# Attention stacks of four rows a dimension on alternate partitions, and padding written two transfers a pair

## What was changed

A stack now has four rows for each dimension: both parts of the query by both parts of the key, so the product low by low is added too. The key stack holds both heads of a pair on 128 partitions, once; the query stack has one copy for each head of the pair, zero in the other head's 64 partitions. The columns of the weights `wq`, `wk` and of their biases are ordered ahead of the launch so that four pairs of one dimension lie side by side in DRAM. A half is still six transfers: four for the query, each on 32 alternate partitions, and two for the key, each on 64. The padding begins with 8 transfers, and then two follow each pair of heads until all 64 are issued.

```diff
-STACK = 3 * HD
 STACK_DMAS = 16 * 6
-HALF = NH // 2
-FILLS = (6, 14, 6, 14, 6, 12, 6)
+HALF = PAIRS // 2
+FIRST_FILLS, STEP_FILLS = 8, 2
...
-    parts = nc.dram_tensor("parts", [2, 2, NH, HD, SEQ], fp32, kind="Internal").ap()
+    parts = nc.dram_tensor("parts", [2, 2, DC, P, SEQ], fp32, kind="Internal").ap()
...
-            qs, ks = (esb(n, [P, NH, SEQ], fp32r) for n in ("q_stack", "k_stack"))
+            qs = esb("q_stack", [P, 2, PAIRS, SEQ], fp32r)
+            ks = esb("k_stack", [P, PAIRS, SEQ], fp32r)
...
-                    sp.dma_start(parts[i].rearrange("v (c h) d t -> (h d) v c t", c=DC),
+                    sp.dma_start(parts[i].rearrange("v c p t -> p v c t"),
                                  qkp[i][:, :, :].bitcast(fp32).rearrange("p v (c t) -> p v c t", c=DC)).then_inc(qk_out[i], 16)
 
             def stacks(b, half):
 
                 held( s0_done, unit(b - 1, (half + 1) * PAIRS // 2))
-                heads = slice(half * HALF, (half + 1) * HALF)
-                for i, (dst, vs) in enumerate(((qs, (0, 1, 0)), (ks, (0, 0, 1)))):
-                    held( qk_out[i], b * 16 + 16)
-                    if isinstance(b, int) and b == 0:
-                        sp.wait_ge(s_empty, i + 1)
-                    for g, v in enumerate(vs):
-                        sp.dma_start(dst[g * HD:(g + 1) * HD, heads, :].bitcast(fp32),
-                                     parts[i, v, heads].rearrange("h d t -> d h t")).then_inc(stacks_in[half], 16)
-
-            firsts, peeled = [sum(FILLS[:i]) for i in range(len(FILLS))], len(FILLS) // 2
-            fill(0, FILLS[0])
+                cols = slice(half * HALF, (half + 1) * HALF)
+
+                held( qk_out[0], b * 16 + 16)
+                if isinstance(b, int) and b == 0:
+                    sp.wait_ge(s_empty, 1)
+                for r in range(2):
+                    rows = slice(r * P // 2, (r + 1) * P // 2)
+                    for v in range(2):
+                        sp.dma_start(qs[r * P // 2 + v:(r + 1) * P // 2:2, r, cols, :].bitcast(fp32)
+                                     .rearrange("p s t -> p (s t)"),
+                                     parts[0, v, half, rows, :].rearrange("(d s) t -> d (s t)", s=HALF)
+                                     .unsqueeze(1).broadcast_to([HD, 2, HALF * SEQ])).then_inc(stacks_in[half], 16)
+                held( qk_out[1], b * 16 + 16)
+                for g in range(2):
+                    sp.dma_start(ks[g:P:2, cols, :].bitcast(fp32).rearrange("p s t -> p (s t)"),
+                                 parts[1, :, half].rearrange("v (d s) t -> d v (s t)", s=HALF)).then_inc(stacks_in[half], 16)
+
+            fill(0, FIRST_FILLS)
             parts_out(0)
             stacks(0, 0)
             stacks(0, 1)
-            for b in range(peeled):
-                fill(firsts[2 * b + 1], FILLS[2 * b + 1])
-                parts_out(b + 1)
-                stacks(b + 1, 0)
-                fill(firsts[2 * b + 2], FILLS[2 * b + 2])
-                stacks(b + 1, 1)
+            filled, peeled = FIRST_FILLS, 0
+            while filled < NE:
+                for s in range(1, PAIRS + 1):
+                    sp.wait_ge(s0_done, unit(peeled, s))
+                    if s == PAIRS // 2:
+                        parts_out(peeled + 1)
+                        stacks(peeled + 1, 0)
+                    if s == PAIRS:
+                        stacks(peeled + 1, 1)
+                    if filled < NE:
+                        fill(filled, STEP_FILLS)
+                        filled += STEP_FILLS
+                peeled += 1
...
-            for stack in (qs, ks):
-                pool.memset(stack[:, :, :].bitcast(fp32).rearrange("p h t -> p (h t)"), 0.0).then_inc(s_empty, 1)
+            pool.memset(qs[:, :, :, :].bitcast(fp32).rearrange("p r s t -> p (r s t)"), 0.0).then_inc(s_empty, 1)
...
-                    pe.matmul(late[:, h * SEQ:(h + 1) * SEQ], qs[:, 2 * s + h, P:SEQ], ks[:, 2 * s + h, :],
+                    pe.matmul(late[:, h * SEQ:(h + 1) * SEQ], qs[:, h, s, P:SEQ], ks[:, s, :],
                               start=(h == 0), stop=False)
...
-                    pe.matmul(ps_s0[:, h * P:(h + 1) * P], qs[:, 2 * s + h, 0:P], ks[:, 2 * s + h, 0:P],
+                    pe.matmul(ps_s0[:, h * P:(h + 1) * P], qs[:, h, s, 0:P], ks[:, s, 0:P],
                               start=(h == 0), stop=False)
...
-    bq, bk = a["L0_attn_bq"].reshape(DC, P), a["L0_attn_bk"].reshape(DC, P)
+    order = np.arange(D).reshape(DC, PAIRS // 2, 2, HD).transpose(0, 2, 3, 1).reshape(-1)
+    bq, bk = a["L0_attn_bq"][order].reshape(DC, P), a["L0_attn_bk"][order].reshape(DC, P)
...
-        "wq": a["L0_attn_wq"].T, "wk": a["L0_attn_wk"].T, "wv": a["L0_attn_wv"].T, "wo": a["L0_attn_wo"].T,
+        "wq": a["L0_attn_wq"][order].T, "wk": a["L0_attn_wk"][order].T, "wv": a["L0_attn_wv"].T, "wo": a["L0_attn_wo"].T,
```

## The program it belongs to

```python
def _L0_attn_ref(x, wq, bq, wk, bk, wv, bv, wo, bo):
    q = (x @ wq.T + bq).reshape(B, S, H, hd)
    k = (x @ wk.T + bk).reshape(B, S, H, hd)
    v = (x @ wv.T + bv).reshape(B, S, H, hd)
    scores = jnp.einsum('bqhd,bkhd->bhqk', q, k) * inv_sqrt_hd
    scores = jnp.where(causal[None, None, :, :], -jnp.inf, scores)
    probs = jax.nn.softmax(scores, axis=-1)
    attn = jnp.einsum('bhqk,bkhd->bqhd', probs, v).reshape(B, S, D)
    return attn @ wo.T + bo
...
x = x + _L0_attn_ref(_layernorm(x, axis=-1), ...)
x = x + _L0_ffn_ref(_layernorm(x, axis=-1), ...)   # softmax gate, top 8 of 64 experts, silu(g) * u
```

## Baseline

| | |
|---|---|
| time, median of 3 runs | 673.48 us (672.34 to 675.9) |
| profiled execution, its own time | 672.44 us |
| its span in the trace | 670.6 us |
| PE, DVE, ACT, POOL busy | 463.7, 456.6, 383.2, 353.0 us |
| DMA, 40 slices of 16.8 us | 8999999999787879263699897888888788834996 |
| bytes moved by DMA | 170.23 MB, mean 254 GB/s |

### Its profile

How to read it: one execution, slowest core, us unless ns; L and a number is a source line. 1 busy time by engine, 2 the same in 40 slices (tenths; PEclk the granted TensorE clock), 3 DMA queues, 4 the chain that set the end, 5 groups by cost and what they waited for, 6 DMA issues and landing times.

```text
span 670.6 us, 13357 instructions
## 1 busy us (share of the span) xinstructions
PE 463.7 (69%) x3577; PEld 423.2 (63%) x3577; DVE 456.6 (68%) x1262; ACT 383.2 (57%) x1159; POOL 353.0 (53%) x338
## 2 busy tenths in 40 slices
PE   2377956768879798762299897899899789861000
PEld 1276846657768686641299897798889788850000
DVE  5345654848887878667378777687778777751877
ACT  2265754748778687641278776677678677730000
POOL 6320000007766446377777787877777777773000
PEclk9867877979898998885599999989899999995555
DMA  8999999999787879263699897888888788834996
GB/s 278 233 325 264 308 337 245 390 247 240 216 218 207 169 215 165 97 240 130 223 313 294 273 289 247 259 273 275 266 277 294 251 268 282 273 116 184 387 351 235
DMA packets 74560, 170.23 MB, mean 254 GB/s; under 512 B 12841, under 2 KB 38876, under 8 KB 72480
## 3 DMA queue, kind: packets, MB, share of 16 engines
q1 hardware_dynamic: 57072, 129.97, 65.7%
q0 software_dynamic: 17456, 39.89, 17.8%
HBM read 89.00 MB, written 86.17 MB: 261 GB/s over the span
## 4 chain that ended last, share of the span: by engine, by line
DMA 30%; issue 10%; DVE 9%; PE 7%; POOL 5%; ACT 2%; POOLq 1%; SPq 0%; DVEq 0%; ACTq 0%
DMA pairs<-osb,tok 23%; POOL pairs L431 4%; DMA rows<-pairs 3%; DMA xall<-pairs 2%; PE bank L661 2%; ACT pr L779 2%; POOL routed L422 1%; PE bank L511 1%; DVE osb L1157 1%; DVE xlo L1122 1%; DVE nm L989 1%; PE bank L671 1%; DMA routed<-rows,slots 1%; DVE wlo L1127 1%; PE bank L555 1%
## 5 line engine op out<-in xcount | busy, mean ns | idle before, releaser
L431 POOL DMA_INDIRECT pairs<-osb,tok x192 | 205.8, 1072 | 58.5 <-issue 55.8
L422 POOL DMA_INDIRECT routed<-rows,slots x128 | 125.5, 981 | 182.7 <-DMA routed<-pad_rows 113.4
L779 ACT ACTIVATE pr<-bank,nm 128x256 f32<-128x256 f32 (+1 forms) x256 | 103.9, 417 | 84.6 <-DVE nm L989 83.0
L989 DVE TENSOR_REDUCE nm<-bank 128x2 f32<-128x512 f32 x64 | 44.1, 690 | 70.5 <-PE bank L530 69.7
L661 PE MATMUL bank<-xhi,whi 128*128 128x336 f32 x256 | 88.2, 344 | 0.0
L661 PE MATMUL bank<-xhi,wlo 128*128 128x336 f32 x256 | 82.6, 323 | 0.0
L661 PE MATMUL bank<-xlo,whi 128*128 128x336 f32 x256 | 82.5, 322 | 0.0
L671 PE MATMUL bank<-cst,xt 112*128 112x112 f32 x384 | 51.3, 272 | 45.0 <-DVE xlo L1122 25.0
L671 PEld LDWEIGHTS bank<-cst,xt 112*128 112x128 f32 x384 | 41.2, 147 | 51.8 <-DVE xlo L1122 26.6
L856 ACT CAST hhi<-hT 128x336 fp32r<-128x336 f32 x64 | 30.3, 473 | 62.6 <-DVE hT L1141 60.0
L1122 DVE TENSOR_TENSOR xlo<-bank,xhi 128x336 fp32r<-128x336 f32 x128 | 58.6, 498 | 10.4 <-ACT xhi L833 10.3
(11 more groups left out here) (168 smaller groups left out, 1239.8 us busy)
## 6 DMA issues: line engine op xcount, KB each, us to landing
routed<-pad_rows SPq DMA_DIRECT2D x64, 462.0 KB, 11.4
xt<-routed SPq DMA_DIRECT2D x64, 462.0 KB, 4.6
wexp<-experts_dram SPq DMA_DIRECT2D x65, 384.0 KB, 3.6
xall<-pairs SPq DMA_DIRECT2D x8, 1024.0 KB, 7.0
rows<-pairs SPq DMA_DIRECT2D x8, 1024.0 KB, 7.2
q_stack<-parts SPq DMA_DIRECT2D x48, 128.0 KB
k_stack<-parts SPq DMA_DIRECT2D x48, 128.0 KB
parts<-q_parts SPq DMA_DIRECT2D x8, 512.0 KB, 4.7
```

The costliest lines, as they stand in the source:

```text
L422: pool.indirect_dma_start(out=routed, out_offset=bass.IndirectOffsetOnAxis(ap=slots[:, t, k:k + 1], axis=0), in_=rows[:, t, :], in_offset= ...
L431: pool.indirect_dma_start(out=pairs, out_offset=bass.IndirectOffsetOnAxis(ap=tok[k][0:PT, j:j + 1], axis=0), in_=osb[k][0:PT, j, :], in_of ...
L779: last = act.activation(dst[s % 2][:, h, :], src[:, h * n:(h + 1) * n], ACT.Exp, bias=nm[:, s % 2, maxima + h:maxima + h + 1], scale=1.0, ...
L989: dve.reduce_max(nm[:, s % 2, 0:2], ps_s1[s % 2][:, :].rearrange("p (h k) -> p h k", h=2), axis=AX.X, negate=True).then_inc(nm1_ready, 1)
```

## Forecast, written ahead of the run

The SP DMA queue was taken to bound the attention stage up to about 150 us. Gains of 20.5 us (later stalls), 1.5 us (first stall) and 2 us (clock) made 24 us, hence 649 us, range 639 to 662.

## Timing with the edit

The kernel now needs 0.55% less time.

The changed kernel takes 667.32 us (median of 20 runs, 661.23 to 673.05), the kernel before 670.97 us (20 runs beside them, 664.01 to 679.53). The ratio is 0.9945, with a 95% interval of 0.9918 to 0.9972: faster by 0.55%, or 3.7 us, where 24 us were forecast. The profiled execution of the changed kernel took 673.05 us itself, the longest of its 20 runs and about as long as that of before; so the two traces show where time went inside the kernel, and not the 3.7 us.

A forecast was written before the change was run, and what follows sets the result against it.

The forecast's parts named there:

- no long run of paddings then stands ahead of a stack: SP queue in the attention stage: with the new padding order, stacks no longer wait behind long padding runs.
- The queue has two speeds: SP's DMA queue before the change: about 410 GB/s writing padding, 110 to 120 GB/s in troughs with the stacks.
- A new half goes at the padding's 400 GB/s: SP queue: a half stack of 1,049 KB takes 2.6 us, so a batch loses about 8 us of queue time.
- Two paddings a pair take 2.3 us: SP queue: padding takes 18.5 us a batch, about 27 us with parts and stacks, against 29.5 us of pairs.
- the 20.5 us of later stalls: TensorE's waits for stacks in batches sharing the queue with padding, 2.8 and 17.7 us, were to go.
- The first stall loses 1.5 us: TensorE's 10.8 us wait before the first scores shrinks about 1.5 us net: faster stack, two more paddings ahead.
- a clock that drops less in stalls: TensorE's clock in the attention stage: fewer stalls may give 2 us.
- The last padding goes out at 138 us: End of padding: about 138 us against 142.5, scatters start no later, experts start earlier by nearly all the gain.
- The strongest way to slower: Stack transfers: alternate partitions stay near 115 GB/s, 9.1 us a half, kernel about 690 us; slower given 0.04.

## Review

### Why the prediction failed

The change has two parts, and they pull opposite ways. The new order of the padding alone, on the old stacks, took 661.46 us where the kernel before took 670.12 (ratio 0.9884, 0.982 to 0.9948). The new stacks alone, with the old order, took 675.94 (1.0098, 1.0059 to 1.0138). Together they gave 667.32 against 670.97 (0.9945). The product of the two ratios, 0.998, lies near that for intervals of this width. The stacks were forecast as the source of the gain; they are the part that costs time. That the kernel came out faster at all is owed to the new order, of which the prediction said that no long run of paddings then stands ahead of a stack, without a price of its own: the direction was right by luck.

**Main cause.** The SP queue needs 36.3 us for a batch where 27 us were forecast, because the new stacks took away the backlog of slow transfers behind which the padding had run at full rate, and because they are themselves less quick than forecast. The paddings of a run landed 1.14 us apart and land about 1.4 us apart now, and there are 64 of them: 411 GB/s fell to 339 GB/s with the 16 DMA engines busy in both, and the engines' time for all padding rose from 77.9 to 89.5 us. Most of the padding's pieces (4,224 B each) take about 164 ns as before; those over 200 ns went from 3.3% to 19.2%. That the backlog decides, and not the shape of the new stacks, was shown both ways. The old stacks, with SP held until each half had landed, gave slow padding (19.7% slow pieces against 5.6% without the wait; 316 GB/s). The new stacks with six narrow transfers behind each half gave fast padding again (6.8%; 413 GB/s). Within that run the six paddings ahead of the first narrow transfer had 26.3% slow pieces and the fifty behind it 4.9%. The shape of the new stacks did not matter where it was varied: neighbouring in place of alternate partitions left 19.5%, and transfers in the form of the new query stacks, placed between old stacks and padding, left it fast (4.9%, one execution). The backlog need not be of stacks: the first eight paddings of the changed kernel, which are issued behind the loads of the inputs, have 4.4% slow pieces, the other 56 have 21.3%.

In microseconds: with the new order and the old stacks a cycle of the queue took 32.0 us, with the new order and the new stacks 36.3 us. Sixteen paddings at 1.4 instead of 1.14 us make an estimated 4.2 us, as much as the whole difference; some 2 us that the quicker stacks save in a cycle and the 3 to 4 us in which the queue stands nearly empty pull opposite ways. That the rate is what makes the new stacks cost time rests on this estimate. TensorE's matmuls on the stacks are no part of it: they take 283 ns in the median with either form.

Point by point, with what the prediction said first:

- *The queue has two speeds, about 410 GB/s for padding and 115 for the old stacks, in 16 partitions each.* Right as a reading of the kernel before. The Trainium skill states in "SBUF — State Buffer", section "Door 1: The DMA port swizzle", that the rate of a transfer depends on how many of 16 ports its partitions reach. By its table 16 neighbouring partitions, from a multiple of 16 on, reach four of them, and its figure for four is about 109 GB/s; the troughs in the trace of before, 100 to 124 GB/s at their lowest, agree.
- *A new half goes at the padding's 400 GB/s, 2.6 us.* Mis-sized, though the direction was right. Six issues of about 0.6 us each make 3.7 us even on an empty queue (2.47 + 1.23 us in the trace), and 4.9 to 5.1 us behind padding. From its first piece to its last a new half took 4.7 to 6.7 us in the trace of the changed kernel; an old half behind padding took 6.2 to 7.1 us in the two traces with old stacks, the kernel before and the new order alone. So a half gained about 1 us, where 4.2 us (6.8 less 2.6) were counted on. That term, called an estimate, had no row of this form behind it: it lent the stacks the rate of the padding.
- *Two paddings a pair take 2.3 us, 18.5 us a batch; with parts and stacks 27 us, which fits under 29.5 us of pairs.* This is the step that failed: the queue did not fit. The parts start at 49.4, 83.8, 122.0 and 158.3 us, so a cycle is (158.3 - 49.4) / 3 = 36.3 us. The padding's rate was taken as its own, and it belonged to what ran ahead of it: sixteen paddings took SP 20.9 to 21.7 us, about 3 us more than forecast. The issue of the two halves of the stacks took 8.6 to 8.8 us (3.7 + 5.1 at most) instead of 5.2, of which the second half's 1.2 to 1.4 us over the first come from standing behind padding. The parts took about 2.5 us, and then came 3 to 4 us in which the queue was nearly empty until they had landed, together some 3 us more than the sum left for them. Of the empty queue little is to be had: with four paddings moved into the gap a cycle still took 35.7 us and the kernel 666.79 us (0.9898, 0.9808 to 0.9987).
- *So the 20.5 us of later stalls go.* They stayed: 36.3 us of queue against 29.5 us of pairs leaves 6.8 us a batch, and TensorE waited 6.4, 6.5 and 6.8 us in the three batches. With the first wait of 9.6 us that makes the 29.3 us, against 31.3 us before.
- *The first stall loses 1.5 us, and a clock that drops less in stalls may give 2 us.* The first wait went from 10.8 to 9.6 us, 1.2 us, about right. The mean granted clock of TensorE from 20 to 325 us was 0.84 in both kernels: it gave nothing, and no row stood behind the 2 us.
- *The last padding goes out at 138 us, so the scatters start no later, and the attention sets the end.* The last padding went out at 169.6 us and the scatters began at 175.4 us instead of 150.6. From the first scatter to the experts' first read it is 148.8 us in the changed kernel, 6.8 us of it waiting for rows; 147.3 us with the new order alone, none of it waiting; 173.2 us in the kernel before, 27.6 us of it waiting. That leaves 142 to 147 us without waits. A first scatter at 175.4 us therefore puts the experts at 317 to 323 us at the earliest, against 324.2 as measured: had the attention run 20 us faster, an estimated 1 to 7 us would have come through. The slack of 27.6 us was spent by the padding that now comes late.

The strongest way to slower that the prediction named, alternate partitions at the old rate of 115 GB/s, did not occur: at that rate a half of 1,049 KB would have taken 9.1 us, and it took 4.7 to 6.7. What it did not name is what the stacks do to the padding behind them.

What stays open is the mechanism inside the DMA engines: which resource makes a fifth of the pieces wait when no backlog stood ahead, what of the backlog counts (its length, its slowness or its narrow shape were not varied one by one), and why SP's issue then blocks with 3 to 5 paddings in flight instead of up to 12 or 13 (they landed 5.4 us after their issue, 11.4 before). The runs show the condition, not the mechanism. It is also not shown how much of the time of each run is due to the rate and how much to the late last padding, since both come together, nor what the new stacks would give at the full rate: the run that restored it added 768 KB to each half and took 683.08 us.

### What to carry to other kernels

A rate read from a trace belongs to a transfer and to what ran ahead of it on the queue. When a change takes the slow transfers away, do not count on the old rate of the bulk behind them: measure that bulk first. A change of two parts should be run part by part: here one part gives 1.2%, the other takes 1.0%, and the time of both together shows neither. And before counting on the slack of an engine off the path, as GpSimd's 27.6 us here, ask what the same change does to its start: the slack can be gone before the critical engine gains anything.

### What the runs showed of the hardware

- The same 462 KB store ran at 411 to 414 GB/s behind a backlog of narrow transfers and at 313 to 346 GB/s without. The busy share of the DMA engines hardly showed it: 102 to 103% in the fast stretches, 95 to 100% in the slow ones.
- The extra time sits in a minority of pieces: the median stays at 164 to 165 ns, and the mean goes from 174 ns in the kernel before to 200 ns in the changed one.
- One narrow transfer of 128 KB between new stacks and padding changed nothing (19.7% slow pieces); six of them did (6.8%).
- The issue of a transfer of the new stacks cost SP about 0.6 us, even on an empty queue, against 0.32 us for the padding's quickest. Neither repeated reads nor alternate partitions set it: the query's transfers read each row twice and the key's once, both on alternate partitions, at 0.59 to 0.60 us in the median, and with neighbouring partitions it was 0.59 us for both. Fewer pieces did not make the issue shorter: a transfer of the old stacks, 128 pieces of 1 KB, cost 0.43 us, and one of the new, with 32 or 64 pieces of 4 KB, 0.6 us.
